# A four-layer convolution kernel: matmuls on zeros at the start, spectral weights on quadrants of TensorE, and a transform without its exchange through DRAM

## The chip, the cores and the metric

The kernel runs on one core of one Trainium2 chip. The metric is the device time of one execution in microseconds. Before the change the median of three runs is 929.23 us (927.81 to 929.69). All numbers are float32.

## The reference, cut to what matters

x has 4 images, 32 channels and 64 x 64 points. Four layers follow one another; each normalises x over the points of a channel (`_gn`), computes a branch and adds it.

```python
x = x + _L0_conv_ref(_gn(x), L0_conv_kernel)     # one 3x3 kernel, edge padding
x = x + _L1_conv_ref(_gn(x), L1_conv_kernel)     # a 3x3 kernel per channel
x = x + _L2_conv_ref(_gn(x), ...)                # spectral
x = x + _L3_conv_ref(_gn(x), ...)                # deformable

# _L2_conv_ref, MODES1 = MODES2 = 16
x_ft = jnp.fft.rfft2(x)
out1 = _contract_tt(x_ft[:, :, :MODES1, :MODES2], a1, b1, c1, d1)
out2 = _contract_tt(x_ft[:, :, -MODES1:, :MODES2], a2, b2, c2, d2)
# both into the corners of a zero spectrum
return jnp.fft.irfft2(out_ft, s=(H, W))

# _contract_tt
o1 = jnp.einsum('jxk,ky,bcxy->jbcxy', cc, dc, xf)
return jnp.einsum('oi,icj,jbcxy->boxy', ac, bc, o1)
```

The change lies in the first layer and in the spectral one. The rest (second layer, the deformable one with its gathers and a loop over 32 tiles) stays as it is.

## The kernel before, in words

Image and channel lie on the 128 partitions, the 4096 points along the free side. There is no scheduler: each engine's program is written out by hand in its own function, runs in that order, and waits on semaphores. A buffer `PS` holds the eight PSUM banks of 512 columns.

**First layer.** SP loads the front constants, x in four parts and weights (L316 to L319). TensorE turns x, four blocks of 128 points at a time (`turn_x`, L1081); ScalarE copies each turned part to `regH` (L530 to L535); `raw_conv(c)` (L1090) convolves the unnormalised x with band matrices that VectorE makes at the start, ten matmuls to each of eight chunks. ScalarE issues the loads of the remaining constants (`spec_d`, `const_d`, L532 and L533) behind its fourth copy. After its eighth copy it takes the root of the variance and scales the eight chunks into `scaled` (L539 to L542). VectorE takes x's statistics, waits for both constants (L820, L821), and then adds each scaled chunk to x and takes new statistics (L824 to L828).

**Spectral layer.** The forward transform goes along the rows by TensorE, through DRAM (`u_swap`), and along the columns (`fh`, L1199) to XF. XF is moved to XB with modes side by side by sixteen DMAs (`xb_move`), eleven from SP and five from POOL. The weights of the mixing are made from AB (a product of the factors a and b) and Mt (from c and d): AB holds the two halves of the spectrum as a matrix of 128 x 128 with zeros off its two diagonal blocks, and `weights` (L1139) multiplies it with Mt, 256 columns. Two such products fill one bank; ScalarE and VectorE copy banks in turn into WM (L549, L842), six banks in rotation. Six of the 32 banks come ahead of the column transform (`WB`), 26 behind it. Then 256 small matmuls mix (L1208), the result goes through DRAM (`mix_swap`) to Z, four matmuls with `fi1` do the inverse transform of one axis (L1216), two copies by ScalarE and two by VectorE bring it to Y (L581, L874), Y goes through DRAM (`y_swap`, L347 to L353) to Yh, and sixteen matmuls with `fi2` do the other axis (L1219). VectorE adds each chunk to x and takes statistics (L875 to L880); the next layer's normalisation waits for all eight.

In the trace a float32 matmul is two matmul instructions, a turn of 128 x 128 is one.

## Time and profile before

| | |
|---|---|
| median of the runs | 929.23 us (927.81 to 929.69) |
| profiled execution | 932.12 us, span of its core 929.8 us |
| TensorE (PE) busy | 774.8 us, 83% of the span |
| VectorE (DVE) busy | 698.1 us, 75% |
| ScalarE (ACT) busy | 579.6 us, 62% |
| GpSimd (POOL) busy | 416.1 us, 45% |
| weight loads (PEld) busy | 486.1 us, 52% |
| granted TensorE clock, mean | 0.933 |

The span runs from the first to the last instruction of the core, and the time of an execution is some 2 us more than it. Busy shares are averages over stages of different kinds; the page's strip of 40 slices shows TensorE at nine tenths from slice 18 on and uneven ahead of it. What a stage is worth is read from the chain of waits and the timeline of that stage.

### The profile page before, as it was taken

How to read it: one execution, taken by the hardware profiler on the slowest of the kernel's cores; microseconds unless marked ns; L12 is line 12 of the kernel's file. 1: busy time of each engine (PE TensorE's matmuls, PEld its weight loads, DVE VectorE, ACT ScalarE, POOL GpSimd, SP SyncE). 2: the span in 40 equal slices, each digit the busy share in tenths (PEclk: the TensorE clock that was granted, in tenths of full speed). 3: DMA queues.
4: the chain of work that ended last, by engine and by line, in shares of the span. 5: the costliest groups of instructions: out<-in, count | busy, mean ns of one | idle time of the engine just before them, and what ended most of it. 6: DMA issues, size and time to landing. Idle time of an engine off the chain costs nothing.

```text
span 929.8 us, 24694 instructions
## 1 busy us (share of the span) xinstructions
PE 774.8 (83%) x9654; PEld 486.1 (52%) x9654; DVE 698.1 (75%) x972; ACT 579.6 (62%) x766; POOL 416.1 (45%) x439
## 2 busy tenths in 40 slices
PE   6798788037969942899999999999999999999996
PEld 6645477014449931455555555555555555555553
DVE  3687424008937691988998998998998998999986
ACT  1513524002143342988888888888888888888884
POOL 6000010000010027577676677677676676677640
PEclk9899979657979975999999999999999999999999
DMA  5100410350005488568868868768768778777750
GB/s 174 62 0 1 90 36 3 46 90 0 1 10 161 115 240 232 155 188 232 236 183 239 228 186 250 213 192 246 210 199 248 201 201 249 202 202 249 198 163 13
DMA packets 97170, 142.82 MB, mean 154 GB/s; under 512 B 42704, under 2 KB 81200, under 8 KB 92544
## 3 DMA queue, kind: packets, MB, share of 16 engines
q1 hardware_dynamic: 84240, 114.53, 43.3%
q0 software_dynamic: 12448, 25.35, 10.3%
q10 hardware_dynamic: 432, 2.21, 0.6%
q8 instruction: 38, 0.62, 0.3%
q14 instruction: 12, 0.10, 0.0%
HBM read 109.01 MB, written 14.68 MB: 133 GB/s over the span
## 4 chain that ended last, share of the span: by engine, by line
PE 65%; DVE 14%; ACT 6%; DMA 6%; SPq 4%; issue 4%; DVEq 0%; ACTq 0%
PE PS L1078 61%; DVE regH L968 4%; ACT regL L672 3%; DVE regL L1016 3%; DVE X L786 2%; PE PS L1357 2%; DVE regW L1016 2%; PE PS L1256 1%; SPq L363 1%; DMA mix_swap<-regU 1%; ACT PAD L521 1%; DMA regW<-y_swap 1%; DMA u_swap<-regU 1%; PE PS L1087 1%; DMA regH<-u_swap 1%
## 5 line engine op out<-in xcount | busy, mean ns | idle before, releaser
L471 POOL DMA_INDIRECT regW<-patch_table,regW x384 | 384.4, 1001 | 132.6 <-issue 107.3
L1078 PE MATMUL PS<-regL 64*128 64x384 f32 x1152 | 227.3, 509 | 18.2 <-DMA regW<-taps 17.6
L1016 DVE SCALAR_TENSOR_TENSOR regW<-regW,PS 128x768 f32<-128x768 f32 x192 | 180.3, 953 | 33.5 <-PE PS L1078 33.3
L1016 DVE SCALAR_TENSOR_TENSOR regL<-regL,PS 128x768 f32<-128x768 f32 x192 | 178.6, 953 | 34.9 <-PE PS L1078 34.6
L672 ACT ACTIVATE regL<-regW,spc 128x768 f32<-128x768 f32 x192 | 174.1, 926 | 47.2 <-PE PS L1078 31.4
L672 ACT ACTIVATE regW<-regW,spc 128x768 f32<-128x768 f32 x192 | 169.9, 926 | 26.7 <-PE PS L1078 23.1
L1078 PEld LDWEIGHTS PS<-regL 64*128 64x128 f32 x1152 | 101.2, 188 | 90.7 <-issue 20.6
L1078 PE MATMUL PS<-regL,regW 64*128 64x384 f32 x384 | 87.9, 535 | 34.9 <-DVE regL L1016 21.1
L1078 PE MATMUL PS<-regL,spc 128*32 128x128 f32 x2560 | 110.4, 277 | 0.2 <-DVE regL L1016 0.2
L1078 PEld LDWEIGHTS PS<-regL,spc 128*32 128x32 f32 x2560 | 80.4, 109 | 52.2 <-issue 50.6
L968 DVE TENSOR_REDUCE regH<-regW 128x192 f32<-128x768 f32 x64 | 96.6, 1510 | 0.0
L1078 PEld LDWEIGHTS PS<-regW,spc 128*32 128x32 f32 x2304 | 63.7, 109 | 54.0 <-issue 44.1
L1078 PE MATMUL PS<-regW,spc 128*32 128x128 f32 x2304 | 89.5, 277 | 0.7
L514 ACT ACTIVATE regL<-PS 128x512 f32<-128x512 f32 (+3 forms) x88 | 45.6, 569 | 66.2 <-PE PS L1256 37.5
L1078 PE MATMUL PS<-PAD,taps 128*128 128x512 f32 x144 | 68.5, 633 | 10.4 <-ACT PAD L521 10.4
L1078 PEld LDWEIGHTS PS<-regL,regW 64*128 64x128 f32 x384 | 28.9, 184 | 66.5 <-DVE regL L1016 36.8
L456 POOL MEMSET regU<- 128x4544 f32 x1 | 3.9, 3884 | 130.4 <-PE PS L1078 130.4
L965 DVE TENSOR_TENSOR regW<-regW 128x768 f32<-128x768 f32 x64 | 62.0, 968 | 0.0
L464 POOL COPY regW<-regW 128x36 uint32 (+1 forms) x32 | 6.8, 211 | 107.4 <-DMA patch_table<-regL 73.7
L1078 PEld LDWEIGHTS PS<-PAD,taps 128*128 128x128 f32 x144 | 29.1, 204 | 47.8 <-issue 40.9
L659 ACT ACTIVATE regL<-regL,spc 128x1536 f32<-128x1536 f32 x32 | 50.0, 1563 | 2.2 <-DMA regL<-positions 2.2
L663 ACT ACTIVATE regL<-regL 128x1536 f32<-128x1536 f32 x32 | 47.0, 1470 | 0.0
(122 smaller groups left out, 794.0 us busy)
## 6 DMA issues: line engine op xcount, KB each, us to landing
regW<-positions SPq DMA_DIRECT2D x32, 1536.0 KB
regL<-positions SPq DMA_DIRECT2D x64, 288.0 KB
patch_table<-regL SPq DMA_DIRECT2D x35, 256.0 KB, 3.2
regW<-patch_table,regW POOLq DMA_INDIRECT x384
regL<-positions SPq DMA_DIRECT2D x64, 96.0 KB
regW<-taps SPq DMA_DIRECT2D x64, 88.0 KB
regL<-taps SPq DMA_DIRECT2D x32, 160.0 KB
regL<-taps SPq DMA_DIRECT2D x32, 144.0 KB
```

The source lines that it names most:

```text
L363: eng.dma_start(pos_rows[n * 128:n * 128 + 128], pos_of(n)).then_inc(stored, 16)
L471: eng.indirect_dma_start(G[:, u, q * 128:(q + 1) * 128], None, table_d, bass.IndirectOffsetOnAxis(ap=slot[:, u, q:q + 1], axis=0)).then_in ...
L514: return eng.activation(out, in_, ACT.Copy)
L659: eng.activation(xs_b[:, u, :], xs_b[:, u, :], ACT.Abs, bias=dn("qx")).then_inc(xdist_ready, 1)
L663: eng.activation(xs_b[:, u, :], xs_b[:, u, :], ACT.Relu, bias=1.0, scale=-1.0).then_inc(xhat_ready, 1)
L672: eng.activation(hat_of(u, s), ys_of(u, s), ACT.Relu, bias=dn("row", s % WJ, s % WJ + 1)).then_inc(e_ready, 1)
L786: link(eng.scalar_tensor_tensor(out=xr, in0=window(c, t), scalar=w("k1", t, t + 1), in1=xr, op0=ALU.mult, op1=ALU.add))
L965: return eng.tensor_tensor(gc, gc, weights.unsqueeze(2).broadcast_to([P, 4 * n, C]), ALU.mult)
L968: eng.tensor_reduce(s.rearrange("p (q c) -> p q c", c=C), g.rearrange("p (q n c) -> p q c n", n=4, c=C), AX.X, ALU.add).then_inc(summed, p ...
L1016: eng.scalar_tensor_tensor(out=e, in0=e, scalar=1.0, in1=PS[:, 2 * v:2 * v + 2, 0:GN], op0=ALU.min, op1=ALU.mult).then_inc(z_ready, 1)
L1078: return eng.matmul(out, lhsT, rhs, start=start, stop=stop)
L1357: ins = eng.transpose(PS[:, 7, n * 128:(n + 1) * 128], Smh[:, u, n * 128:(n + 1) * 128], ident)
```

## The change

- **Start.** VectorE zeroes 512 columns of `scaled` first; TensorE multiplies them three times (`HOLD`) ahead of the first turn of x. ScalarE does the root and the scaling of the first chunks between its copies of turned x.
- **Mixing weights.** Each product with zeros in it becomes four matmuls of 64 rows by 64 columns, on the four quadrants of the array: rows of one half of the spectrum, to the same or the other half of the partitions. Four products make a group of two banks; ScalarE copies the first, VectorE the second, three pairs of banks in rotation. Columns of `fh` and the blocks of `xb_move` are put in another order to match (512-byte pieces in place of 1024).
- **Inverse transform.** The first step has channels on the partitions: Z's blocks of 32 columns are the weights and `fi1` streams. Y's copies write it so that blocks of 128 columns can be turned by TensorE (`transpose`), and four copies bring the turned blocks to Yh. `y_swap` and its nine DMAs are gone.

```diff
-WB = 6
+WB = 3
+HOLD = 3
...
-        def Y_image(b):
-            return Y.rearrange("p (y b o) -> p b y o", b=B, o=C)[:, b]
+        def Y_part(k):
+
+            return Y.rearrange("p (h r y) -> p y r h", h=H, r=2)[:, 4 * k:4 * k + 4]
...
-            return XB[64 * s + 32 * ri:64 * s + 32 * ri + 32, s * 4 + b, :], XF[32 * b:32 * b + 32, q * M:(q + 1) * M]
+            rows = XBf[64 * s + 32 * ri:64 * s + 32 * ri + 32, b * M + s * (M // 2):b * M + s * (M // 2) + M // 2]
+            return row_blocks(rows, 2, 4 * M + (M // 2) * (1 - 2 * s), M // 2), XF[32 * b:32 * b + 32, q * M:(q + 1) * M].rearrange("p (k n) -> p k n", k=2)
...
-            eng.wait_ge(y_copied_a, 2)
-            eng.wait_ge(y_copied_v, 2)
-            eng.dma_start(y_d, Y).then_inc(y_stored, 16)
-            eng.wait_ge(y_stored, 16)
...
                 copy(regH[:, g * 512:(g + 1) * 512], PS[:, 6 + g % 2, :]).then_inc(xt_copied, 1)
-            eng.wait_ge(var_ready, 1)
...
+                if g == 4:
+                    eng.wait_ge(var_ready, 1)
+                    eng.activation(std[:, :], var_eps[:, :], ACT.Sqrt).then_inc(std_ready, 1)
+                    eng.wait_ge(raw_bias_ready, 1)
+                    scale_raw(0)
+                if g > 5:
+                    scale_raw(g - 5)
+            for c in range(3, CH):
+                scale_raw(c)
...
             def weights(lo, hi):
-                for g in range(lo, hi, 2):
+                for g in range(lo, hi):
                     eng.wait_ge(w_done, g + 1)
-                    copy(WM[:, :, 2 * g:2 * g + 2].rearrange("p m n -> p n m"),
-                         PS[:, 2 + g % 6, :].rearrange("p (n m) -> p n m", n=2)).then_inc(w_copied_a, 1)
+                    copy(WM[:, 0:M // 2, 4 * g:4 * g + 4].rearrange("p m n -> p n m"),
+                         PS[:, 2 + 2 * (g % 3), :].rearrange("p (n m) -> p n m", n=4)).then_inc(w_copied_a, 1)
...
+            eng.memset(scaled[:, 0:512], 0.0).then_inc(zeros_made, 1)
             eng.wait_ge(first_consts_loaded, 16)
...
-                eng.tensor_copy(Y_image(g), PS[:, g, :].rearrange("p (y o) -> p y o", y=MY)).then_inc(y_copied_v, 1)
+                eng.tensor_copy(Y_part(g), y_part(g)).then_inc(y_copied_v, 1)
+            for g in range(1, 4, 2):
+                eng.wait_ge(y_turned, g + 1)
+                eng.tensor_copy(regW[:, 2048 + g * 512:2560 + g * 512], PS[:, 4 + g, :]).then_inc(yh_copied_v, 1)
...
+            eng.wait_ge(zeros_made, 1)
+            for _ in range(HOLD):
+                mm(PS[:, 0, :], scaled[:, 0:128], scaled[:, 0:512])
             eng.wait_ge(first_consts_loaded, 16)
             turn_x(0)
...
-                    for n in range(2):
-                        ins = mm(PS[:, 2 + g % 6, n * M:(n + 1) * M], AB[:, 2 * g + n].rearrange("p s r c -> p (s r c)"), Mt)
+                    for n in range(4):
+                        for swapped in (0, 1):
+                            for s in range(S):
+                                rows, to = slice(64 * s, 64 * s + 64), 64 * (s ^ swapped)
+                                ins = mm(PS[to:to + 64, 2 + 2 * (g % 3) + swapped, n * 128:(n + 1) * 128],
+                                         AB[rows, 4 * g + n, s].rearrange("p r c -> p (r c)"), Mt[rows, swapped * 128:swapped * 128 + 128])
                     ins.then_inc(w_done, 1)
...
-            for g in range(4):
-                mm(PS[:, g, :], k("fi1")[0:64], Z[:, g * 512:(g + 1) * 512]).then_inc(y_done, 1)
-            eng.wait_ge(yh_loaded, 16 * 8)
+            Zv = Z.rearrange("p (b y o) -> p b y o", b=B, y=MY)
+            for y in range(MY):
+                for b in range(B):
+                    ins = mm(PS[32 * b:32 * b + 32, y // 4, (y % 4) * 128:(y % 4) * 128 + 128], Zv[:, b, y, :], k("fi1")[0:64])
+                if y % 4 == 3:
+                    ins.then_inc(y_done, 1)
+            eng.wait_ge(y_copied_a, 2)
+            eng.wait_ge(y_copied_v, 2)
             for q in range(16):
+                ins = eng.transpose(PS[:, 4 + q // 4, (q % 4) * 128:(q % 4) * 128 + 128], Y[:, q * 128:(q + 1) * 128], ident)
+                if q % 4 == 3:
+                    ins.then_inc(y_turned, 1)
+            for q in range(16):
+                if q % 4 == 0:
+                    eng.wait_ge((yh_copied_a, yh_copied_v)[q // 4 % 2], q // 8 + 1)
                 ins = mm(PS[:, q // 2, (q % 2) * 256:(q % 2) * 256 + 256], Yh[:, q, :], k("fi2"))
```

ScalarE's program at the start, before. L514 is the copy of turned x (to `regH`), L541 the scaling of a raw chunk (to `regU`), L537 the root.

```order
L510 DMA cst<-in_const 128x128
L511 ACT_TABLE_LOAD
L514 ACTIVATE regH<-PS 128x512 [waits xt_done] x4
L532 DMA spc<-in_spec 128x2112
L533 DMA cst<-in_const 128x2069
L514 ACTIVATE regH<-PS 128x512 [waits xt_done] x4
L537 ACTIVATE std<-var_eps 128x1 [waits var_ready]
L541 ACTIVATE regU<-PS,regW,rstd 128x512 [waits raw_done,raw_bias_ready]
L541 ACTIVATE regU<-PS,regW,rstd 128x512 [waits raw_done] x7
```

The same place of the changed program; L511 is the copy there, L529 the scaling, L540 the root.

```order
L507 DMA cst<-in_const 128x128
L508 ACT_TABLE_LOAD
L511 ACTIVATE regH<-PS 128x512 [waits xt_done] x4
L534 DMA spc<-in_spec 128x2112
L535 DMA cst<-in_const 128x2069
L511 ACTIVATE regH<-PS 128x512 [waits xt_done]
L540 ACTIVATE std<-var_eps 128x1 [waits var_ready]
L529 ACTIVATE regU<-PS,regW,rstd 128x512 [waits raw_done,raw_bias_ready]
L511 ACTIVATE regH<-PS 128x512 [waits xt_done] x2
L529 ACTIVATE regU<-PS,regW,rstd 128x512 [waits raw_done]
L511 ACTIVATE regH<-PS 128x512 [waits xt_done]
L529 ACTIVATE regU<-PS,regW,rstd 128x512 [waits raw_done] x6
```

The root and two scalings now stand among the copies; the two loads of constants keep their place behind the fourth copy.

TensorE's program around the end of the weights and the inverse transform, before: the weights (to `PS` from `spc`, `regL`), the mixing (8x64), the first step of the inverse transform (128x512) and its second (128x256).

```order
L1078 MATMUL PS<-spc,regL 128x256 [waits w_copied_a]
L1078 MATMUL PS<-spc,regL 128x256
L1078 MATMUL PS<-spc,regL 128x256 [waits w_copied_v]
L1078 MATMUL PS<-spc,regL 128x256
L1078 MATMUL PS<-regW,regH 8x64 [waits xb_loaded,xb_loaded_p,w_copied_v,w_copied_a]
L1078 MATMUL PS<-regW,regH 8x64 x255
L1078 MATMUL PS<-regU,cst 128x512 [waits z_loaded]
L1078 MATMUL PS<-regU,cst 128x512 x3
L1078 MATMUL PS<-cst,regW 128x256 [waits yh_loaded]
L1078 MATMUL PS<-cst,regW 128x256 x15
```

The same place of the changed program; L1089 is `mm` there, L1244 the turn of Y's blocks.

```order
L1089 MATMUL PS<-spc,regL 64x128 [waits w_copied_v,w_copied_a]
L1089 MATMUL PS<-spc,regL 64x128 x15
L1089 MATMUL PS<-regW,regH 8x64 [waits xb_loaded,xb_loaded_p,w_copied_v,w_copied_a]
L1089 MATMUL PS<-regW,regH 8x64 x255
L1089 MATMUL PS<-cst,regU 32x128 [waits z_loaded]
L1089 MATMUL PS<-cst,regU 32x128 x63
L1244 MATMUL PS<-cst,regW 128x128 [waits y_copied_v,y_copied_a]
L1244 MATMUL PS<-cst,regW 128x128 x15
L1089 MATMUL PS<-cst,regW 128x256 [waits yh_copied_a]
L1089 MATMUL PS<-cst,regW 128x256 x3
L1089 MATMUL PS<-cst,regW 128x256 [waits yh_copied_v]
L1089 MATMUL PS<-cst,regW 128x256 x3
```

A group of weights now waits for both engines' copies, and the second step waits for copies where it waited for a DMA.

## Rows read from the trace of the kernel before

**Rows 1.** The page, part 4: shares of the chain of waits by engine.
```profile
PE 65%; DVE 14%; ACT 6%; DMA 6%; SPq 4%; issue 4%; DVEq 0%; ACTq 0%
```

**Rows 2.** Timeline of 0 to 70 us: start, us, engine, line, operation, [idle before <-releaser].
```profile
5.83 1.94 PE L1087 MATMUL PS<-cst,X 128*128 128x128 f32 x8 [5.83 <-DMA X<-in_x]
8.54 4.50 PE L1078 MATMUL PS<-regW,regH 128*128 128x128 f32 x20 [0.78 <-ACT regH L514]
...
20.00 0.60 ACT L514 ACTIVATE regH<-PS 128x512 f32<-128x512 f32 x1 [5.47 <-PE PS L1087]
...
20.38 0.45 ACTq L533 DMA_DIRECT2D cst<-in_const  x1
...
23.89 2.34 PE L1078 MATMUL PS<-regW,regH 128*128 128x128 f32 x20
...
28.80 0.68 DVE L822 TENSOR_TENSOR spc<-spc,cst 64x512 f32<-64x512 f32 x1 [0.82 <-DMA cst<-in_const]
...
39.63 0.69 DVE L828 BATCH_NORM_STATS2 stats<-X 128x6 f32<-128x512 f32 x1
```

**Rows 3.** Timeline, the first convolution with 512 columns, from 43 us.
```profile
43.30 27.11 PE L1078 MATMUL PS<-PAD,taps 128*128 128x512 f32 x57 [3.85 <-ACT PAD L521]
...
45.14 0.33 PEld L1078 LDWEIGHTS PS<-PAD,taps 128*128 128x128 f32 x1 [0.52 <-issue]
46.00 0.33 PEld L1078 LDWEIGHTS PS<-PAD,taps 128*128 128x128 f32 x1 [0.52 <-issue]
```

**Rows 4.** Windows of 1 us: busy us of each engine (x instructions), PEclk, DMA.
```profile
48.00:49.00 1.00, 1.00 (x3) 0.41 (x3) 0.00 (x0) 0.98 (x2) 0.00 (x0) 0.93 0.00 0
...
130.00:131.00 1.00, 1.00 (x6) 0.90 (x5) 0.85 (x1) 0.12 (x1) 0.42 (x1) 0.97 0.52 125
```

**Rows 5.** Timeline of the mixing weights and the mixing's first matmuls.
```profile
126.05 24.65 PE L1078 MATMUL PS<-spc,regL 128*128 128x256 f32 x104
...
151.86 3.53 PE L1078 MATMUL PS<-regW,regH 128*8 128x64 f32 x236 [1.15 <-ACT regW L514]
```

**Rows 6.** Groups by line and form, 99 to 152 us: busy us, mean ns.
```profile
L514 ACT ACTIVATE regW<-PS 128x512 f32<-128x512 f32 x16 | 16.8, 1051 | 16.3 <-PE PS L1078 16.3
L845 DVE COPY regW<-PS 128x512 f32<-128x512 f32 x16 | 16.6, 1039 | 15.2 <-PE PS L1078 15.2
...
L514 ACT ACTIVATE regL<-PS 64x512 f32<-64x512 f32 x7 | 6.6, 1131 | 0.0
```

**Rows 7.** Timeline: matmuls on column tiles of 32 and on row tiles of 64.
```profile
80.21 2.83 PE L1078 MATMUL PS<-spc 64*32 64x128 f32 x96
...
511.99 1.56 PE L1078 MATMUL PS<-regL 64*128 64x384 f32 x8
```

**Rows 8.** Timeline of the inverse transform.
```profile
184.23 7.19 PE L1078 MATMUL PS<-regU,cst 64*128 64x512 f32 x8 [19.86 <-DMA regU<-mix_swap]
...
191.46 0.69 DVE L874 COPY regW<-PS 128x512 f32<-128x512 f32 x1 [2.72 <-PE PS L1078]
192.22 0.36 SPq L347 DMA_DIRECT2D y_swap<-regW  x1
196.11 3.75 SPq L353 DMA_DIRECT2D regW<-y_swap  x8
...
207.37 9.44 PE L1078 MATMUL PS<-cst,regW 128*128 128x256 f32 x32 [15.95 <-DMA regW<-y_swap]
209.48 0.69 DVE L878 TENSOR_TENSOR X<-X,PS 128x512 f32<-128x512 f32 x1 [17.33 <-PE PS L1078]
```

**Rows 9.** The chain of waits in the mixing: start us, us, what.
```profile
156.65 1.98 PE PS L1078 x128
...
160.39 1.98 PE PS L1078 x128
```

**Rows 10.** The tile regH, 125 to 152 us: issues (min/median/max ns), and DMA to landing.
```profile
L335 SPq DMA_DIRECT2D regH<-regU x11: 590/591/616, 127.0 to 133.4; - x11
...
DMA to landing us min/median/max: 1.7/1.8/2.2
```

More of the change, by code:

```diff
@@ L580, in _ @@
                 eng.wait_ge(y_done, g + 1)
-                copy(Y_image(g), PS[:, g, :].rearrange("p (y o) -> p y o", y=MY)).then_inc(y_copied_a, 1)
+                copy(Y_part(g), y_part(g)).then_inc(y_copied_a, 1)
+            for g in range(0, 4, 2):
+                eng.wait_ge(y_turned, g + 1)
+                copy(regW[:, 2048 + g * 512:2560 + g * 512], PS[:, 4 + g, :]).then_inc(yh_copied_a, 1)
             normalise(3, Xr, into_pad)
@@ L1458, in constants @@
     fh[0, :, 0], fh[0, :, 1], fh[1, :, 0], fh[1, :, 1] = np.cos(ang), -np.sin(ang), np.sin(ang), np.cos(ang)
-    put("fh", fh.reshape(128, 64))
+    place = np.zeros((128, 2, S, MX))
+    for half in range(S):
+        for j in range(MX):
+            x = (j + half * MX // 2) % MX
+            place[:, :, half, j] = fh.reshape(128, 2, S, MX)[:, :, half if x < MX // 2 else 1 - half, x]
+    put("fh", place.reshape(128, 64))
     ang = two_pi * kx[:, :, None] * np.arange(H) / H
```

42 lines of the change are left out of this document (20 added, 22 removed).

## The prediction, on record before the changed kernel ran

> **What bounds the kernel now.** I read the chain of waits first, by its shares and then in order of time, and the timeline next to it. TensorE holds 65% of the chain [rows 1], and most of that lies in the loop over 32 tiles at the end, which the change doesn't touch. All that changes lies ahead of 222 us, in three stretches, and there the chain runs straight through, one engine at a time, so a microsecond saved on it is a microsecond at the end, as long as nothing else comes last.
>
> The start, 0 to 40 us. TensorE begins at 5.83 with x; twenty matmul instructions of the raw convolution take 4.50 us at 8.54 and 2.34 us at 23.89 [rows 2]. The same work at half the pace is 1.2 GHz against 2.4 (the clock column reads full there, before its first event, so I go by the durations). On the chain this delays ScalarE's fourth copy to 20.00, behind which stand the two loads of constants (20.38); VectorE waits for them until 28.80, and from there its eight pairs of add and statistics, 0.69 us each, run nearly without a gap to 40.3 [rows 2].
>
> The mixing weights, 126 to 152 us. 104 instructions of 256 columns take 24.65 us [rows 5]; ScalarE and VectorE take turns with the banks, 1.05 and 1.04 us each [rows 6]. TensorE is the bound there, the copies wait for it.
>
> The inverse transform, 184 to 209 us. Eight instructions of 512 columns (7.19 us), a copy, then the exchange through DRAM: stored at 192.22, loads issued from 196.11, first matmul behind them at 207.37 [rows 8].
>
> **Part 1, the zeros and ScalarE's order.** Added: a VectorE fill of 512 columns at the start (estimated 0.7 us, from its 0.69 us rows of that width; VectorE waits for constants then anyway) and three matmuls, six instructions of 512 columns. At the low clock these take 0.86 us each, the distance of the weight loads at 45.14 and 46.00 [rows 3], so 5.2 us, from about 1.5 to 6.7. That holds x back by 0.9 us. In return the clock: in two dense runs that began at the low clock it was up in the microsecond from 48 after a start at 43.30, and in that from 130 after one at 126.05 [rows 3 to 5]; so I expect it up around the end of the zeros, and the gaps behind them (under 1 us, for ScalarE's copies) not to lower it. TensorE's work from 5.83 to the fourth copy is 1.94 + 4.50 + 4.5 us and some 2 us of turns, 12.9 us; at full pace that is 6.4 less. Take off the 0.9, and 0.5 because two copies of 0.60 now follow one another behind turns that are faster than they: the constants are asked for 5.0 us earlier. VectorE's loop then starts at 28.80 + 0.7 - 5.0 and stays the bound: TensorE's last raw chunk would be scaled about 31.2, and VectorE reaches its eighth chunk about 33.3. So moving the scaling between the copies hides under the constants and is worth nothing by itself; without it TensorE's second half would wait for the last copy, as before, and come out about level with VectorE. **5.0 us off**; if the clock rises only behind the turns, 4; if not at all, 0.9 us lost.
>
> **Part 2, the mixing weights on quadrants.** Each product of 128 rows, half of them zeros, becomes four of 64 rows by 64 columns. Thirteen groups (of 16) stand in the stretch from 126.05, each 16 matmuls, 32 instructions of 128 columns, and fill two banks, one for ScalarE and one for VectorE at the same time. The price hangs on how many quadrants run side by side. One instruction of 128 columns alone takes a quarter of one of 512: 0.21 us at the low clock, 0.107 at the high. No row has 64x64 tiles. The nearest: four column tiles of 32, 96 instructions in 2.83 us, so 29 ns each, nearly four at a time; and two row tiles of 64, eight of 384 columns in 1.56 us where one after another would be 2.6 [rows 7]. Tiles overlap in both directions, so I take four at a time: 1.7 us a group at the low clock, 0.85 at the high. Bounds: two at a time doubles this, none quadruples it. The copies then bound: 512 columns, again with 256 bytes between elements written. Alone they take 1.05, back to back seven on ScalarE of like stride took 6.6, 0.94 each [rows 6]; I take 1.0 a group. The stretch: 4.0 us at the low clock (2.35 groups), the third group's matmuls done at 130.6, its copy at 131.7, ten more at 1.0: 141.7, the mixing at 141.8 instead of 151.86. **10.1 us off**, 9.5 to 10.7 by the two copy times.
>
> TensorE's program grows by 768 instructions here. In the mixing it stopped although nothing was waited for, and 128 matmuls came every 3.74 us (156.65, 160.39) [rows 9]. At 32 a microsecond the new stretch asks for 128 in 4.0, just above. I cost it at nothing; if it starves, the mixing may lose one more such gap, 1.5 us. The exchange that the mixing also waits for keeps its bytes, in twice as many pieces of 512 bytes: eleven issues of 0.59 us from 127.0 on, the last at 133.4, landing 2.2 us after its issue at the worst [rows 10], at 136.2, hidden. If an issue costs double it lands at 143.1, and 1.3 us come back.
>
> In that stretch two quadrants with different rows write one bank, in different partitions; the row tiles of the loop write two banks [rows 7], and no row of before has it the other way. The Trainium skill (TensorEngine Tiling (Array Packing), "Restrictions and Gotchas") says that different row tiles cannot access the same PSUM bank at the same time; by that rule at most two would run together, and the stretch would be the first rival below.
>
> **Part 3, the inverse row transform.** Counted from z's arrival (184.23). First step: 128 instructions of 64 rows, 32 columns of weights and 128 columns replace eight of 512; four tiles side by side, at the low clock that stretch had throughout, 53 ns each: 6.8 + 0.2 us, against 7.19. The last copy now writes 128 bytes apart: 0.69 as before or 1.05 as in the weights; I take 1.0, so Y stands at 8.1 (before 7.9). Gone: the store and the eight loads, 192.22 to 207.37, with SP's issues; nothing else on SP stands behind them before the patches of the last layer, far later. New: 16 turns, 0.21 us each at the low clock, 3.4 + 0.2 us, to 11.8. The four copies behind them (0.60 and 0.69) run beside the later turns, and the last stage needs only the first of them to begin. It begins at 11.9 instead of 23.14: **11.2 us off**; 13 if the clock is already up. VectorE adds from 2.1 us after that start [rows 8]; TensorE has been at work without a long break by then, so the clock should come up earlier in the last stage: 0.5 off, 0 to 1.5.
>
> **Sum.** 5.0 + 10.1 + 11.2 + 0.5 = 26.8 us. The profiled execution took 932.12 us (span 929.8), so 905.3 for it; it was 2.9 above the median of the runs shown, 929.23, and I forecast against the median: **902.4 us**. From 222 us on I expect the same rows at a constant shift: the convolutions start after an idle TensorE before and after, and the loop has its own bounds.
>
> **Rivals.**
> - *The weights give nothing.* Either two quadrants at a time only (4.0 us at 3.4 a group, then 11.8 groups at 1.71: the mixing at 151.4), or the two copies, now at the same time and into the same partitions, slow each other to twice their time (13 x 1.9). For it: no row shows 64x64 tiles, nor ScalarE and VectorE writing such strides together for long. Against it: rows 7. Sum 17.2: 912.0 us. By the skill's rule above this would happen.
> - *The zeros don't lift the clock.* The clock rose 4 to 5 us after a dense start, and the zeros last 5.2; a later rise meets the sparser turns and copies, and before, that pattern ran from 5.83 to past 13 us without it. Then 0.9 lost in place of 5.0 won: 908.3 us. That is the case in which this part doesn't do what it says.
> - *The other side: quadrants one after another.* If 64x64 tiles don't overlap at all, a group costs 3.41 us at the high clock and 6.8 at the low: 4.0 us for 0.6 groups, then 12.4 x 3.41, the mixing at 173.5, 21.6 us later than now, against 16.7 won elsewhere: 934.1 us. It decides from about 3.1 us a group. Rows 7 speak against it, in each direction by itself.
>
> **Chances.** Forecast 0.64, the weights give nothing 0.14, no clock 0.14 (both together inside these, near 918), one after another 0.04, the rest 0.04 for something I don't see. The range for 8 in 10: below, 10.7 for the weights, 13 for the inverse transform, 1.0 for the last stage and 5.5 at the start make 30: 899. Above, it takes in the clock's failure and most of the weights': 911. Within 0.2% (1.9 us) a measurement can't tell this kernel from no change; only a chance sum lands there: 0.02. Slower is the last rival and a part of the unseen: 0.05. Faster 0.93.
>
> **What would show it.** Part 1: twenty instructions of the first raw convolution in about 2.4 us instead of 4.50; the load of constants issued near 15.4; VectorE's first add near 24.5. Part 2: from the first of the thirteen groups to the mixing 15.8 us instead of 25.8; copies of ScalarE and VectorE back to back, TensorE waiting for them; a group's 32 instructions in under 1 us at the high clock. If TensorE has no idle there and its groups take 1.7 or 3.4 us, the tiles are the failed step; if single copies last 1.9, the copies. Part 3: no y_swap rows, 16 turns right behind the last copy of Y, the last stage 12 us after z's arrival. The forecast is wrong if the shift at 222 us is not the shift at the end, or if one of the three falls short by more than its bounds.

## The result, and the profile after

The changed kernel takes 907.75 us (median; 907.59 to 909.11), beside 929.46 (927.81 to 932.35) for the kernel before: ratio 0.977, 95% interval 0.9744 to 0.9796. The forecast was 902.4, its range 899 to 911. By medians 21.7 us were won where 26.8 were expected. The two profiled executions stand further apart, 932.12 and 907.70 us, so the ledger below, which is read from them, adds up to 24.1, and 0.3 more lie outside the span. Medians here leave out runs far above the rest of their kernel: one of e6 (1510.43 us) and two of the kernel before beside e9 to e11 (1082.97 and 1157.66).

The shares of the chain hardly moved [rows 1]; the page after has

```profile
PE 65%; DVE 16%; ACT 7%; DMA 5%; issue 3%; SPq 3%; DVEq 0%; ACTq 0%
```

The start, from the timeline of the kernel after (start, us, engine, line, operation, [idle before <-releaser]); it answers to [rows 2]:

```profile
1.48 4.93 PE L1089 MATMUL PS<-regU 128*128 128x512 f32 x6 [1.48 <-DVE regU L803]
6.24 1.04 PE L1098 MATMUL PS<-cst,X 128*128 128x128 f32 x8
8.11 2.42 PE L1089 MATMUL PS<-regW,regH 128*128 128x128 f32 x20 [0.83 <-ACT regH L511]
...
14.58 0.60 ACT L511 ACTIVATE regH<-PS 128x512 f32<-128x512 f32 x1 [2.98 <-PE PS L1098]
14.96 0.45 ACTq L535 DMA_DIRECT2D cst<-in_const  x1
...
23.35 0.68 DVE L830 TENSOR_TENSOR spc<-spc,cst 64x512 f32<-64x512 f32 x1 [6.39 <-DMA cst<-in_const]
...
34.04 0.69 DVE L836 BATCH_NORM_STATS2 stats<-X 128x6 f32<-128x512 f32 x1
```

The zeros run from 1.48 to 6.41. The turns behind them take 1.04 us for 1.94, the first twenty matmuls of the raw convolution 2.42 for 4.50: full pace from the first of them. The constants are asked for 5.4 us earlier, and VectorE's last statistics of the stage start at 34.04 instead of 39.63.

The weights and the mixing, from the same view; the first and third row answer to [rows 5]:

```profile
121.23 16.12 PE L1089 MATMUL PS<-spc,regL 64*64 64x128 f32 x416
123.28 1.35 ACT L511 ACTIVATE regW<-PS 128x512 f32<-128x512 f32 x1 [4.76 <-PE PS L1089]
139.35 2.75 PE L1089 MATMUL PS<-regW,regH 128*8 128x64 f32 x96 [1.99 <-ACT regW L511]
143.21 1.98 PE L1089 MATMUL PS<-regW,regH 128*8 128x64 f32 x128 [1.11 <-issue]
146.67 1.98 PE L1089 MATMUL PS<-regW,regH 128*8 128x64 f32 x128 [1.49 <-issue]
150.13 1.98 PE L1089 MATMUL PS<-regW,regH 128*8 128x64 f32 x128 [1.48 <-issue]
153.87 0.64 PE L1089 MATMUL PS<-regW,regH 128*8 128x64 f32 x32 [1.76 <-issue]
```

The groups by line and form, 119 to 160 us (busy us, mean ns | idle before us), show what bounds the first of these stretches; they answer to [rows 6]:

```profile
L511 ACT ACTIVATE regW<-PS 128x512 f32<-128x512 f32 x13 | 15.6, 1422 | 5.1 <-PE PS L1089 5.1
L853 DVE COPY regW<-PS 128x512 f32<-128x512 f32 x13 | 15.6, 1362 | 1.6 <-PE PS L1089 1.6
```

Both engines copy for 15.6 us of it. The first copy takes 1.35 us; the other twelve stand back to back, (15.6 - 1.35) / 12 = 1.19 us each (the means count queueing twice, the busy time does not). TensorE waits for the last of them, 1.99 us, and then meets four stops of its own, of 1.11, 1.49, 1.48 and 1.76 us, in which it waited for nothing that the profile shows ("issue"). Before there were three.

Windows of 1 us of that wait (busy us of PE, PEld, DVE, ACT and POOL with instructions, PEclk, DMA share, GB/s):

```profile
138.00:139.00 1.00, 0.00 (x0) 0.00 (x0) 1.00 (x2) 1.00 (x2) 0.00 (x0) 0.92 0.00 0
139.00:140.00 1.00, 0.65 (x28) 0.68 (x32) 0.24 (x1) 0.25 (x1) 0.00 (x0) 0.50 0.00 0
140.00:141.00 1.00, 1.00 (x48) 1.00 (x40) 0.00 (x0) 0.00 (x0) 0.00 (x0) 0.50 0.06 16
```

TensorE idle, the granted clock falls to its lower level (0.50 of 2.4 GHz), and the mixing's first 96 matmuls take 2.75 us. The 16 GB/s of the last row are one packet of 16 KB on the instruction queue. Between 139 and 156 us that queue is the only one in the DMA view, with five such packets, one to each of the five stretches; by their times I take them for pieces of TensorE's program:

```profile
q8 instruction: 5, 0.08, 1.9%
```

The inverse transform, in the timeline; it answers to [rows 8]:

```profile
173.49 7.05 PE L1089 MATMUL PS<-cst,regU 64*32 64x128 f32 x128 [18.98 <-DMA regU<-mix_swap]
...
180.61 1.01 DVE L882 COPY regW<-PS 128x512 f32<-128x512 f32 x1 [2.38 <-PE PS L1089]
...
181.77 3.65 PE L1244 MATMUL PS<-cst,regW 128*128 128x128 f32 x16 [1.22 <-DVE regW L882]
...
185.21 7.77 PE L1089 MATMUL PS<-cst,regW 128*128 128x256 f32 x32
```

The last stage begins 11.72 us behind z, where it began 23.14 behind it. No row of the DRAM exchange is left.

The ledger of the two profiled executions, each line the change of the distance between two marks:

| stretch | expected | read |
|---|---|---|
| start, to the end of the second statistics, where their aggregate starts (40.35, now 34.77) | 5.0 | 5.58 |
| from there to the weights (126.05, now 121.23) | 0 | -0.76 |
| weights, to the mixing (25.81 us, now 18.12) | 10.1 | 7.69 |
| mixing (12.51 us, now 15.16) | 0 | -2.65 |
| exchange of z (19.86, now 18.98) | 0 | 0.88 |
| inverse transform, to the last stage | 11.2 | 11.42 |
| last stage, to the end of its statistics | 0.5 | 0.76 |
| all behind it | 0 | 1.2 |

### The profile page after: what moved, and what is told of

Read it like the earlier page. It is cut to its first block, busy times and chain, and to the rows that moved or that the text cites. A ratio compares the mean times of both kernels' runs of the same rounds, so it can differ in the third digit from the quotient of the medians.

```text
span 905.7 us, 25755 instructions
## 1 busy us (share of the span) xinstructions
PE 763.1 (84%) x10180; PEld 478.7 (53%) x10180; DVE 702.5 (78%) x975; ACT 584.0 (64%) x768; POOL 415.7 (46%) x439
## 4 chain that ended last, share of the span: by engine, by line
PE 65%; DVE 16%; ACT 7%; DMA 5%; issue 3%; SPq 3%; DVEq 0%; ACTq 0%
PE PS L1089 61%; DVE regH L979 4%; ACT regL L679 3%; DVE regL L1027 2%; DVE X L793 2%; PE PS L1387 2%; ACT regW L511 2%; DVE regW L1027 2%; PE PS L1286 2%; SPq L360 1%; DMA cst<-in_const 1%; DMA mix_swap<-regU 1%; ACT PAD L518 1%; DMA u_swap<-regU 1%; ACT regH L511 1%
## 5 line engine op out<-in xcount | busy, mean ns | idle before, releaser
L1089 PE MATMUL PS<-regL 64*128 64x384 f32 x1152 | 228.2, 511 | 18.7 <-DMA regW<-taps 18.7
L1089 PEld LDWEIGHTS PS<-regL 64*128 64x128 f32 x1152 | 101.9, 188 | 91.2 <-issue 21.6
L1089 PE MATMUL PS<-regL,regW 64*128 64x384 f32 x384 | 87.9, 535 | 34.6 <-DVE regL L1027 20.9
L1089 PE MATMUL PS<-regL,spc 128*32 128x128 f32 x2560 | 110.4, 277 | 0.2 <-DVE regL L1027 0.2
L1089 PEld LDWEIGHTS PS<-regL,spc 128*32 128x32 f32 x2560 | 80.4, 109 | 52.2 <-issue 50.6
L1089 PEld LDWEIGHTS PS<-regW,spc 128*32 128x32 f32 x2304 | 63.7, 109 | 54.2 <-issue 44.2
L1089 PE MATMUL PS<-regW,spc 128*32 128x128 f32 x2304 | 89.5, 277 | 0.8 <-ACT regH L511 0.2
L511 ACT ACTIVATE regL<-PS 128x512 f32<-128x512 f32 (+3 forms) x88 | 45.3, 570 | 66.4 <-PE PS L1286 36.8
L1089 PE MATMUL PS<-PAD,taps 128*128 128x512 f32 x144 | 67.7, 626 | 13.7 <-ACT PAD L518 13.7
L1089 PEld LDWEIGHTS PS<-regL,regW 64*128 64x128 f32 x384 | 28.9, 184 | 66.1 <-DVE regL L1027 36.5
L1089 PEld LDWEIGHTS PS<-PAD,taps 128*128 128x128 f32 x144 | 28.8, 202 | 50.6 <-issue 42.7
```

The source lines that it names most:

```text
L511: return eng.activation(out, in_, ACT.Copy)
L1089: return eng.matmul(out, lhsT, rhs, start=start, stop=stop)
```

## The experiments

Twelve kernels ran, on four chips, with the kernel before beside them on each (medians 929.16 to 930.09). Where one is set against the changed kernel's 907.75, a difference of less than 1 us can't be read. Theory and rivals were: the copies, now two at a time, disturb each other; the mixing loses to its program and not to its data; the start and the inverse transform are worth what the ledger says.

**Copies without a stride** (e1). WM is laid out so that both copies write 128 neighbouring numbers at a time; the mixing then reads with a step of 1 KB.

```
-  WM = regW[:, :].rearrange("p (m n) -> p m n", n=64)
+  WM = regW[:, :].rearrange("p (n m) -> p n m", m=M)
...
-  copy(WM[:, 0:M // 2, 4 * g:4 * g + 4].rearrange("p m n -> p n m"),
+  copy(WM[:, 4 * g:4 * g + 4, 0:M // 2],
...
-  XB[:, :, m], WM[:, m, :])
+  XB[:, :, m], WM[:, :, m])
```

> The weights' copies write 128 columns side by side (WM with the 64 weights of a mode apart and the modes together) in place of single columns 256 bytes apart; the mixing reads them 1024 bytes apart instead. Theory A, that two engines writing with a stride into the same partitions get in each other's way: single copies fall from 1.35 us to 0.6 (ScalarE) and 0.7 (VectorE), as the unstrided copies of this size, the thirteen groups then go at TensorE's pace or its program's (0.85 to 0.95 us a group instead of 1.19), TensorE does not idle for 2.0 us ahead of the mixing, and the mixing begins 3 to 5 us earlier. Theory B, that reading PSUM at the same time as the other engine and TensorE is what costs: copies stay above 0.9. If TensorE's strided reading costs, the mixing's matmuls come slower than 15 ns each between stops.

903.31 us (900.95 to 904.42), ratio 0.9702 [0.967, 0.9734]. The copies take 0.60 and 0.69 us, and TensorE becomes the bound, 0.87 us a group. Timeline of this kernel:

```profile
121.05 14.24 PE L1089 MATMUL PS<-spc,regL 64*64 64x128 f32 x416
136.14 2.89 PE L1089 MATMUL PS<-regW,regH 128*8 128x64 f32 x96 [0.85 <-ACT regW L511]
139.46 11.90 PE L1089 MATMUL PS<-regW,regH 128*8 128x64 f32 x416 [0.43 <-issue]
```

The mixing starts 15.1 us behind the weights, not 18.1: 3.0 of the 4.4 us that the medians gain; the rest is not traced. Its matmuls now last 11.90 / 416 = 28.6 ns at a granted clock of 1.00, where they lasted 15.5 (1.98 / 128): the strided read costs TensorE almost double. The first 96, which no stop divides, say the same: 2.89 us here, 1.53 in e8, both at 1.00. Yet the mixing as a whole is not longer (15.2 us): at this pace the stops go. So what the mixing of the changed kernel loses, it loses to the arrival of its program, not to its matmuls.

**Copies in turn** (e2). Same copies, but each engine waits for the other's: the first line stands on ScalarE, the last on VectorE.

```
+  if g:
+      eng.wait_ge(w_copied_v, g)
...
+  eng.wait_ge(w_copied_a, g + 1)
```

> VectorE's copy of a group of weights waits for ScalarE's of the same group, and ScalarE's next for VectorE's; nothing else changes. Theory A (the two engines disturb each other when they copy at once): a single copy falls from 1.35 us to 1.05 and 1.04 as in the kernel before, and a group takes 2.2 us. Rival (the new form, four runs of 128 in place of two of 256, costs that much by itself): a copy stays at 1.35 and a group takes 2.8 us. Either way the mixing begins later than in the changed kernel: by 13 us under A, by 20 under the rival.

919.74 us (one run). Timeline of this kernel:

```profile
124.43 1.07 ACT L511 ACTIVATE regW<-PS 128x512 f32<-128x512 f32 x1 [1.22 <-DVE regW L856]
125.60 1.01 DVE L856 COPY regW<-PS 128x512 f32<-128x512 f32 x1 [1.27 <-ACT regW L511]
...
151.68 4.85 PE L1092 MATMUL PS<-regW,regH 128*8 128x64 f32 x224 [4.71 <-issue]
```

Alone, the same copies take 1.07 and 1.01 us, as before [rows 6]; two at a time they took 1.35 and then 1.19. The new form of the copy is not slower in itself. The last row is the mixing's first stretch: TensorE's program is the changed kernel's, but behind weights this slow the stop at 96 is not there.

**The clock kept up** (e3). Two products of 512 columns bridge the wait ahead of the mixing.

```
   weights(WB, 16)
+  eng.wait_ge(f_copied_a, 1)
+  for _ in range(2):
+      mm(PS[:, 0, :], regL[:, 0:128], regL[:, 0:512])
```

> Two matmuls of 512 columns are added behind the last weights, into a bank that is free, so that TensorE is at work in the 2.0 us in which it waited for the last copies. Theory (the clock fell in that idle time, and the mixing's first 96 matmuls ran at 1.2 GHz): those matmuls take 1.5 us in place of 2.75, and the granted clock stays at full; the stops behind them stay, so the mixing ends about 1 us earlier. Rival (the first 96 were slow because the program arrived slowly): they take 2.7 us as before, at full clock.

907.33 us (906.69 to 907.92), ratio 0.975 [0.9722, 0.9778]: no gain that can be told from the changed kernel. Timeline of this kernel:

```profile
140.36 1.52 PE L1089 MATMUL PS<-regW,regH 128*8 128x64 f32 x92
143.93 1.98 PE L1089 MATMUL PS<-regW,regH 128*8 128x64 f32 x128 [2.04 <-issue]
147.93 1.98 PE L1089 MATMUL PS<-regW,regH 128*8 128x64 f32 x128 [2.02 <-issue]
```

The clock reads 1.00 from 138 to 141 us and the first stretch takes 1.52 us, not 2.75; the stop behind it lasts 2.04, not 1.11, and the next two 2.02 each, not 1.49 and 1.48. What the clock gives, the pieces of program take back: the mixing takes 15.8 us, not 15.2. The first stretch also has four matmuls fewer, 92 for 96: the four added ahead of it moved the stop by just as many.

**No zeros** (e4).

```
-HOLD = 3
+HOLD = 0
```

> No matmuls on zeros at the start; ScalarE's new order and all else stay. Theory (all of the gain at the start is TensorE's clock): the first two raw convolutions take 4.5 us again, the constants are asked for near 20.0 and land near 28.8, the second layer starts 5 to 5.6 us later than in the changed kernel, and the time is 5 us above it. Rival (the new order of ScalarE carries a part): the second layer starts less than 4 us later.

908.69 us (906.78 to 912.67), ratio 0.978 [0.974, 0.9819]; 0.9 us by medians. Timeline of this kernel:

```profile
8.72 4.50 PE L1089 MATMUL PS<-regW,regH 128*128 128x128 f32 x20 [0.78 <-ACT regH L511]
...
14.43 2.44 PE L1089 MATMUL PS<-regW,regH 128*128 128x128 f32 x20 [0.69 <-ACT regH L511]
```

Here the pace doubled between the first block and the second; in the profile of before the second block, at 14.58, still took 4.53. Up to there the programs of the two are alike on TensorE, so without zeros the moment of the rise differs between executions. That the times scatter for this reason is not shown: they spread over 5.9 us here and 1.5 in the changed kernel, but over 6.3 in e5, which has the zeros. The statistics end at 37.34, 2.6 later than with zeros and not 5 to 5.6 as expected; behind the third convolution's statistics 0.9 of that is left (239.01, now 238.12), and at the end of this execution nothing.

One line of the mixing bears on where the pieces of TensorE's program end:

```profile
140.45 1.64 PE L1089 MATMUL PS<-regW,regH 128*8 128x64 f32 x102 [2.12 <-ACT regW L511]
```

With the six matmul instructions on zeros gone, the first stop stands six matmuls later, at 102 and not at 96. And after a wait of 2.12 us the granted clock was still 1.00 in the first stretch, where the changed kernel's had fallen to 0.50 after 1.99.

**ScalarE's old order** (e5). Square root and scalings stand again behind all eight copies.

```
-      if g == 4:
-          eng.wait_ge(var_ready, 1)
...
-      if g > 5:
-          scale_raw(g - 5)
-  for c in range(3, CH):
+  eng.wait_ge(var_ready, 1)
...
+  for c in range(CH):
       scale_raw(c)
```

> ScalarE's square root and its scalings of the raw blocks go back behind all eight copies of the turned input; everything else is as in the changed kernel. Theory: the move was worth nothing, since the raw transform's second half still ends ahead of the constants at 23.4 us; the time stays within 0.5 us of the changed kernel's 907.7. Rival: the second half now waits for ScalarE longer than the constants do, and the statistics end 1 to 2 us later, about 909.5.

907.84 us (905.22 to 911.49), ratio 0.977 [0.972, 0.9821]. By medians nothing. Timeline of this kernel:

```profile
24.06 10.72 PE L1085 MATMUL PS<-regW,regH 128*128 128x128 f32 x80 [2.26 <-ACT regU L529]
...
35.63 0.69 DVE L831 TENSOR_TENSOR X<-X,regU 128x512 f32<-128x512 f32 x1 [0.81 <-ACT regU L529]
```

The second half of the raw transform starts at 24.06 instead of 21.01. TensorE waited 2.26 us for ScalarE ahead of it, the granted clock then reads 0.50 from 25 to 27 us, and the 80 matmuls take 10.72 us instead of 9.04. VectorE waits for the last two scalings, 0.73 and 0.81 us. The statistics end 2.3 us later; 0.6 of that stands ahead of the edit, as the zeros took 5.49 us for 4.93. The third convolution starts 1.26 later. Further on SP issued the ten stores of positions in 10.21 us, the changed kernel's execution in 12.92, and the lag was gone. A cost of up to 1 us stays open.

**The old exchange** (e6). Four products of 512 columns, one store, eight loads, as before.

```
+  eng.dma_start(y_d, Y).then_inc(y_stored, 16)
...
+          eng.dma_start(Yh[at:at + 16], y_v[hh, ri]).then_inc(yh_loaded, 16)
...
+  for g in range(4):
+      mm(PS[:, g, :], k("fi1")[0:64], Z[:, g * 512:(g + 1) * 512]).then_inc(y_done, 1)
```

> The inverse transform goes back to four products of 512 columns and the exchange through DRAM (one store, eight loads); the rest is as in the changed kernel. Theory: the stretch from the arrival of z to the last stage is 23.1 us again and not 11.7, so the time is 907.7 + 11.4 = 919.1, 918 to 920.5. Rival: a part of the gain comes from the clock, which the turns on TensorE lift earlier for the stage behind them; then the last stage and its statistics are also slower by 1 us or more, and the time is 920.5 or above.

917.58 us (915.93 to 917.75), ratio 0.9862 [0.9808, 0.9917]; 9.8 us back by medians, a little under the 918 to 920.5 expected. Timeline of this kernel:

```profile
171.84 7.19 PE L1090 MATMUL PS<-regU,cst 64*128 64x512 f32 x8 [18.52 <-DMA regU<-mix_swap]
194.43 9.50 PE L1090 MATMUL PS<-cst,regW 128*128 128x256 f32 x32 [15.40 <-DMA regW<-y_swap]
```

From z to the last stage 22.59 us, to the third convolution 38.6 where the changed kernel has 26.9: 11.7 us for the part. z itself came 1.65 us earlier in this execution, ahead of anything that the edit touches; that is most of the difference to the 9.8, if the other runs were like it.

**The old weights** (e7). Whole products with zeros in half the columns, copies by turns, and with them the old order of `fh` and the old pieces of `xb_move`.

```
-  for swapped in (0, 1):
-      for s in range(S):
...
+  for n in range(2):
+      ins = mm(PS[:, 2 + g % 6, n * M:(n + 1) * M], AB[:, 2 * g + n].rearrange("p s r c -> p (s r c)"), Mt)
```

> The mixing weights go back to one product of 64 rows each with zeros in half of its columns, copied by ScalarE and VectorE in turn; the rest is as in the changed kernel. Theory: the weights take 7.7 us more and the mixing behind them 2.7 us less, because its program then stops three times and not four and begins at the full clock: net 5 us, 912.7, 912 to 913.5. Rival: the mixing's loss belongs to some other part of the change (the zeros, the inverse transform), and the time rises by the weights' 7.7 us alone, to 915.4.

912.37 us (910.91 to 913.46), ratio 0.9818 [0.9777, 0.986]: the quadrants are worth 4.6 us net, where the ledger has 7.69 - 2.65 = 5.0. Timeline of this kernel:

```profile
145.44 3.42 PE L1088 MATMUL PS<-regW,regH 128*8 128x64 f32 x230 [1.15 <-ACT regW L510]
```

The mixing has three stops again and takes 13.1 us. The first stands at 230, six matmuls ahead of its place in the kernel before, as many as the zeros add; pieces of 128 also end at 102, and no stop shows there.

**Runs of four** (e8). WM keeps its layout; each copy goes over it mode by mode, four neighbouring numbers (16 bytes) at a time, and the step is on the PSUM side.

```
-  copy(WM[:, 0:M // 2, 4 * g:4 * g + 4].rearrange("p m n -> p n m"),
-       PS[:, 2 + 2 * (g % 3), :].rearrange("p (n m) -> p n m", n=4))
+  copy(WM[:, 0:M // 2, 4 * g:4 * g + 4],
+       PS[:, 2 + 2 * (g % 3), :].rearrange("p (n m) -> p m n", n=4))
```

> The quadrants' copies keep their destination but go over it mode by mode, four neighbouring numbers (16 bytes) at a time, and read PSUM with a step of 512 bytes; nothing else is changed. Theory: what makes two copies at a time slow is the writing of single numbers 256 bytes apart; in runs of four they take 0.6 to 0.8 us, TensorE bounds the weights at 0.87 us a group (14.2 us in all for 16.1), the mixing keeps its contiguous reads at 15 ns a matmul and begins about 2 us earlier and without the idle spell ahead of it: 904 to 905.5. Rival: the number of elements with a step counts, on whichever side, and the copies stay at 1.19 us or above: 907.7 or more.

902.97 us (901.25 to 904.25), ratio 0.9707 [0.9665, 0.9749], under the 904 to 905.5 expected. Timeline of this kernel:

```profile
127.92 0.60 ACT L511 ACTIVATE regW<-PS 128x512 f32<-128x512 f32 x1 [0.28 <-PE PS L1089]
128.79 0.69 DVE L853 COPY regW<-PS 128x512 f32<-128x512 f32 x1 [0.18 <-PE PS L1089]
135.70 1.53 PE L1089 MATMUL PS<-regW,regH 128*8 128x64 f32 x96 [0.87 <-ACT regW L511]
139.26 5.44 PE L1089 MATMUL PS<-regW,regH 128*8 128x64 f32 x256 [2.03 <-issue]
146.19 1.98 PE L1089 MATMUL PS<-regW,regH 128*8 128x64 f32 x128 [1.48 <-issue]
149.65 0.64 PE L1089 MATMUL PS<-regW,regH 128*8 128x64 f32 x32 [1.48 <-issue]
```

The copies wait for TensorE now, one group every 0.87 us, and the mixing starts 14.8 us behind the weights. The write of single numbers 256 bytes apart was the cost; the step on the reading side costs nothing here. The mixing still takes 14.6 us: the granted clock was low in the second stretch (0.50 from 140 to 142 us, 256 matmuls in 5.44 us with no stop between), and the first stop still stands behind 96 matmuls.

**Runs of two** (e11). The same with 8 bytes at a time.

```
+  copy(WM[:, 0:M // 2, 4 * g:4 * g + 4].rearrange("p m (j n) -> p j m n", j=2),
+       PS[:, 2 + 2 * (g % 3), :].rearrange("p (j n m) -> p j m n", j=2, n=2))
```

> As the copies in runs of four, but two neighbouring numbers (8 bytes) at a time. Theory: what costs is the number of separate places written per copy, so 256 places instead of 128 cost between the 0.60/0.69 of runs of four and the 1.19 of single numbers, about 0.8 to 1.0 us a copy. Rival: any run longer than one number is enough, 0.60 on ScalarE and 0.69 on VectorE, and the time is that of the runs of four, 903.

903.86 us (one run); the copies take 0.76 on ScalarE and 0.75 on VectorE, in 13 each, a little under the 0.8 to 1.0 expected; the time is that of the runs of four, as TensorE's 0.87 us a group hides them. So the cost falls with the length of the run: 1.19 at 4 bytes, 0.76 at 8, 0.60 and 0.69 at 16, and no less than that with 128 numbers in a row (e1).

**The start alone** (e9). The kernel before with the zeros and ScalarE's new order.

```
+  eng.memset(scaled[:, 0:512], 0.0).then_inc(zeros_made, 1)
...
+  for _ in range(HOLD):
+      mm(PS[:, 0, :], scaled[:, 0:128], scaled[:, 0:512])
...
+      if g > 5:
+          scale_raw(g - 5)
```

> The kernel before with the two edits of the start alone: the zeros ahead of x, and ScalarE's scalings moved up between its copies. Theory: undone one at a time (no zeros: 908.7, the old order of ScalarE: 907.8, both against 907.8 with the whole change) the two cost about 1 us and nothing, but together they are worth what the front of the profile showed, 5 to 5.6 us, since either of them alone already brings the constants and the second half of the raw transform forward; the time is 923.5 to 925. Rival: the profile of the kernel before caught a late rise of the clock, and over many executions the start is worth only what the single edits showed, 1 to 2.6 us: 926.5 to 928.

923.86 us (921.17 to 927.52, 10 runs), ratio 0.9942 [0.9921, 0.9962]: 5.9 us less than the 929.78 of before beside it. In its trace the statistics end at 35.17 and the weights start at 121.15. Each half of this part, undone alone, cost 0.9 and 0.1 us by medians, both together 6. The traces show part of how they hang together. ScalarE's fourth copy, up to which its order plays no part, starts at 20.00 in the kernel before, at 17.35 without zeros (e4, where the clock rose earlier), at 14.58 in the changed kernel and at 15.20 with the old order (e5). So the zeros win 2.8 to 5.4 us there, depending on when the clock would have risen without them, and with the old order 1.7 of it is lost again at ScalarE. Why each alone costs so little by medians is not shown; the kernel before with the zeros alone did not run.

**The place in the program** (e10). Runs of four, with 96 products of the identity ahead of u's exchange and 32 behind the mixing; the result uses none.

```
+  for _ in range(96):
+      mm(PS[:, 1, 0:16], ident, ident[:, 0:16])
   eng.wait_ge(wk_loaded, 64)
```

> The kernel with copies in runs of four, and beside it 96 small matmuls of the identity while TensorE waits for the exchange of u, and 32 more while it waits for z, so that the program behind them keeps its place; nothing of the result uses them. Theory: the mixing stops at fixed places of the program, one every 128 matmuls with their loads; 96 more ahead of it put the places at 0, 128, 256 and 384 of the mixing instead of 96, 224, 352 and 480, so three stops remain inside it and the mixing takes 12.5 us for 14.6: 901 us, 900.3 to 901.7. Rival: the stops come from time or from traffic of other queues and not from the place in the program; then they stay where they are, at 96 and behind, and the time stays at 903 or rises by the added matmuls.

927.65 us, ratio 0.9984 [0.9965, 1.0002]: the forecast of the time fell, by two errors of mine. A product is two matmuls with their loads, not one, so the places moved by 192; and 153 of them took 32.61 us, so the column step of the forward transform began at 140.59 and not at 113.92, where the run of e8 had it. Timeline of this kernel:

```profile
108.14 32.61 PE L1089 MATMUL PS<-cst 128*128 128x16 f32 x153 [0.45 <-issue]
140.59 7.07 PE L1089 MATMUL PS<-cst,regH 128*128 128x64 f32 x32
...
162.42 2.43 PE L1089 MATMUL PS<-regW,regH 128*8 128x64 f32 x160 [0.87 <-ACT regW L511]
166.10 1.98 PE L1089 MATMUL PS<-regW,regH 128*8 128x64 f32 x128 [1.25 <-issue]
169.56 1.98 PE L1089 MATMUL PS<-regW,regH 128*8 128x64 f32 x128 [1.48 <-issue]
173.02 1.53 PE L1089 MATMUL PS<-regW,regH 128*8 128x64 f32 x96 [1.48 <-issue]
```

The question it was built for has its answer all the same. The stops stood at 96, 224, 352 and 480; moved by 192 and taken modulo 128 they should stand at 32, 160, 288 and 416. The one at 32 does not show, the others stand there, and the mixing takes 12.1 us.

**The place again, with tiny products** (e12). 64 pairs ahead and 64 behind, 8 weight columns each, and Y's copies in runs of four.

```
+  for _ in range(32):
+      mm(PS[0:8, 1, 0:16], ident[:, 0:8], ident[:, 0:16])
-  return Y.rearrange("p (h r y) -> p y r h", h=H, r=2)[:, 4 * k:4 * k + 4]
+  return Y.rearrange("p (h r y) -> p h r y", h=H, r=2)[:, :, :, 4 * k:4 * k + 4]
```

> The kernel with copies in runs of four, with two edits more. First: 32 tiny calls (8 weight columns, 16 columns moved; a call is two matmuls with their loads, so 64 pairs) while TensorE waits for u, and 32 while it waits for z; nothing of the result uses them. They move the mixing's stops from 96, 224, 352 and 480 to 160, 288 and 416, where the run with the identity's matmuls had them, without that run's 37 us of work. Second: the copies behind the inverse column transform in runs of four. Theory: mixing 12.1 us for 14.6, the last Y copy 0.7 us for 1.0, and the added calls lie inside the waits: 903.0 - 2.5 - 0.3 = 900.2, 899.2 to 901.3. Rival: the mixing gained in that run because the engine had been busy all the way ahead of it (no 10 us of idle before the last step of the transform), and not from the places; then the stops stay at 96 and behind and the time is 902.5 to 903.5.

901.05 us (898.82 to 902.90), ratio 0.9688 [0.9657, 0.9718]: inside the 899.2 to 901.3 expected and the fastest of all, but its interval overlaps that of the runs of four, and what was to bring it there did not come. Timeline of this kernel:

```profile
135.36 2.43 PE L1089 MATMUL PS<-regW,regH 128*8 128x64 f32 x160 [0.85 <-ACT regW L511]
139.41 1.98 PE L1089 MATMUL PS<-regW,regH 128*8 128x64 f32 x128 [1.62 <-issue]
143.15 1.98 PE L1089 MATMUL PS<-regW,regH 128*8 128x64 f32 x128 [1.76 <-issue]
147.16 2.39 PE L1089 MATMUL PS<-regW,regH 128*8 128x64 f32 x96 [2.03 <-issue]
```

The stops stand at 160, 288 and 416 as foretold, with 5.7 us of idle ahead of the column step of the forward transform, so it is the place and not the busy engine. But each lasts longer than in the run before: 128 matmuls every 3.74 and 4.01 us, there every 3.46. The mixing takes 14.2 us for 14.6, not 12.1: of the 2.5 us expected, 0.4. Why one piece of program takes 3.46 us in one execution and 4.01 in another stays open. Y's last copy takes 0.69 us for 1.01. The rest of the 1.9 us between the two medians is not accounted for.

## Why the prediction was right, and where not

**The start (5.0): right in size, 5.58 in the trace, 5.9 alone on the chip; the split was not.** The clock was up when x came, as argued from the two dense runs [rows 3, 4]. "Worth nothing by itself" for ScalarE's order holds by medians (0.1 us), but its reason failed in the trace: with the old order the second half did not "come out about level with VectorE", it came out some 1.7 us behind (e5), and TensorE's clock fell in the wait. Nor do the 5 us belong to the zeros by themselves: undone alone they cost 0.9 us by medians and 2.6 at the end of the statistics (e4).

**The weights (10.1): the step that missed was the copy, taken at 1.0 us "again with 256 bytes between elements written".** The 1.05 of [rows 6] has one engine copying at a time. Two at a time took 1.35 and then 1.19: 12 x 0.19 is 2.3 us, and 2.4 are missing, against bounds of 9.5 to 10.7; by the sign that the prediction set for itself, this part failed. The 0.94 beside it came from other company than the text took it for. Timeline of the kernel before:

```profile
98.96 6.58 ACT L514 ACTIVATE regL<-PS 64x512 f32<-64x512 f32 x7
...
100.04 4.52 DVE L835 COPY regL<-PS 64x512 f32<-64x512 f32 x5
```

VectorE copied at the same time there, single numbers 512 bytes apart as ScalarE did, but into the other 64 partitions, and neither was slowed (0.94 and 0.90 each). So two at a time is not enough for the loss. That it takes the same partitions, as in the weights, fits both cases and was not tried by itself. The text had the mechanism, as half of a rival ("slow each other to twice their time"), but its sum used a price from the other condition. The matmuls were right: four quadrants side by side, 0.87 us a group, against the 0.85 worked out from [rows 7]. The Trainium skill (TensorEngine Tiling (Array Packing), "Restrictions and Gotchas") says that different row tiles cannot use one PSUM bank at the same time. By that rule a group would have taken 1.7 us, the prediction's estimate for two quadrants at a time; the traces of e1 and e8, where the copies are no bound, disagree, with 0.87 us a group.

**The mixing (0): the step that missed was "I cost it at nothing".** The prediction named the loss, "one more such gap, 1.5 us", and set it at zero because 32 matmuls a microsecond in the weights seemed slow enough to keep the program ahead. It asked whether the weights would starve, and not how much program is left in hand where they end. The places hardly moved: the 768 instructions are 384 matmuls with their loads, over all sixteen groups, or three whole pieces of 128 (in the stretch itself 312). Pieces end at 96, 224, 352 and 480 matmuls into the mixing; before, with stops at 236, 364 and 492, one must have ended at 108 too, and no stop showed there. As I read it, the program ran ahead during the slow weights (104 matmuls in 24.65 us) and could not with 32 matmuls every 1.19 us. Two runs bear this out: with the old weights (e7) the stop at 102 doesn't show, and with the copies in turn (e2), at 2.28 us a group, the one at 96 doesn't. The stops add up to 5.84 us for 4.50, the matmuls to 9.33 for 8.01, because the first 96 ran at the low clock: 1.34 and 1.32 make the 2.65. The second half of it is no gain of its own: with the clock kept up (e3) the stops grew instead, and where it stayed up by itself after the same wait (e4, e6) the mixing still took 14.9 us.

**The inverse transform (11.2): right, 11.42 in the ledger, 11.7 by undoing it.** From z to the last stage 11.72 us against the 11.9 foretold. The copies took 1.01 and 1.04 for the 1.0 taken.

**The last stage (0.5): 0.76.** Behind it the shift is not quite constant, it grew from 22.9 to 24.1, a sign that the prediction had named for being wrong: TensorE met the third convolution's first blocks at the higher clock in this execution (8.74 us for 9.95). That term was missing; whether it is the change's is open, as kernels with the same program there took 8.72 (e5) to 10.21 us (e11).

That the sum still came out inside the range is owed in part to the range: it was drawn up to 911 for a failure of the clock or of the weights, and took in the 2.4 and 2.65 us lost at the copies and the mixing. The three rivals fell: the quadrants run four at a time and the copies do not double; the zeros do lift the clock; and no tile waits for another. On the whole 5.4 us were missing from the forecast. The copies make 2.4 of it and the mixing 2.65. The other lines of the ledger came out better than expected, by 2.4 together, and 0.3 outside the span; but the profiled execution of before lay 2.7 above the median of the runs beside the changed kernel's, and that of after lay at its median, so the medians show none of it.

## What to carry to other kernels

A duration read from a trace holds for the company that it was read in: when a change lets two engines copy at the same time into the same partitions, price the pair, and give scattered writes runs of 16 bytes where the layout allows it. When a change multiplies an engine's instructions, ask how far its program is ahead where the stretch ends, not only whether it keeps up within it; a place can be moved by a few empty instructions in a wait, though that alone brought 0.4 us here (e12). And undo parts both one by one and together, since an edit can look worthless by medians alone whose pair is worth 6 us.

## What the runs showed of the hardware

- ScalarE and VectorE together, both from PSUM to single numbers 256 bytes apart in the same partitions: 1.35 us for the first copy of 512 columns, 1.19 back to back, alone 1.01 to 1.07; in runs of 8 bytes 0.76 and 0.75, of 16 bytes 0.60 and 0.69. Single numbers 512 bytes apart, each engine into its own 64 partitions at the same time: 0.94 and 0.90.
- TensorE's program comes in pieces of 16 KB, 128 matmuls with their loads, one every 3.46 to 4.01 us when the engine waits for it. The pieces end at fixed places of the program: 96 matmuls into the mixing, 102 with six matmuls fewer ahead (e4), 92 with four more (e3). With 64 or 192 more (e12, e10) they stand at 160, 288 and 416, and the one due at 32 does not show; nor does the first where slower weights ran ahead (at 96 in e2, at 102 in e7). A pace under 27 to 31 ns a matmul was thus not kept up in straight code here: the strided mixing at 28.6 ns ran almost without a stop, the contiguous one at 15.5 ns had three or four.
- A moving operand read with a step of 1 KB took 28.6 ns per matmul of 64 columns, contiguous 15.5, both at a granted clock of 1.00.
- Two row tiles that write one bank at the same time, each in its own half of the partitions, did not wait for each other (0.87 us for 32 instructions).
